# Minus the maxima as a seed in PSUM in place of a fourth product

## The diff under test

From the second block on, the first unit of every block (7 of 16 units of a chunk) gets no fourth product. Instead ScalarE writes minus the maxima, with the right-hand bias added where it applies, to the unit's PSUM tensor, and TensorE's three products add to what stands there. ScalarE reads a tile `m_all` (128 x 2 x 512) that holds the row on all partitions. The DMA queue of SP fills it once for each chunk: `m_row` goes to DRAM, and comes back to 128 partitions. The seed is queued on ScalarE right behind the block's two exponentials, and TensorE waits for it ahead of the unit's products.

```diff
@@ -80,6 +80,12 @@
 NEARS = len(NEAR_UNITS)
 
 RIGHTS = sum(1 for kt in range(T) if right_based(CH - 1, kt))
+
+
+def seeds_to(i, c, b):
+
+
+    return (BLOCKS - 1) * (CH * i + c) + b
 
 
 def nears_to(c, u):
@@ -221,6 +227,7 @@
             return ctx.enter_context(nc.semaphore(name))
 
         g_dram = nc.dram_tensor("bias_by_distance", (H, GW), F32, kind="Internal").ap()
+        m_dram = nc.dram_tensor("minus_maxima", (2, QB), F32, kind="Internal").ap()
         xs_dram = nc.dram_tensor("sorted_tokens", (MT * P, D), F32, kind="Internal").ap()
         ys_dram = nc.dram_tensor("sorted_outputs", (MT * P, D), F32, kind="Internal").ap()
 
@@ -244,6 +251,8 @@
         q_lo = sb("q_lo", [P, S], F32R)
         m_row = [sb(f"m_row{p}", [P, QB], F32R) for p in range(2)]
         one_row = sb("one_row", [P, P], F32R)
+
+        m_all = sb("m_all", [P, 2, QB])
         v_sb = [sb(f"v_sb{p}", [P, T, P]) for p in range(2)]
         max_tables = sb("max_tables_sb", [P, 2 * TE])
         e_max = [max_tables[:, h * TE:(h + 1) * TE] for h in range(2)]
@@ -391,6 +403,10 @@
 
             return sum(1 for n in RIGHT_FORMED if n) * i + sum(1 for n in RIGHT_FORMED[:c + 1] if n)
 
+        def has_seed(u):
+
+            return u % BLOCK == 0 and u > 0
+
         def pair_of(c):
 
             return c // CH, c % CH
@@ -454,6 +470,21 @@
             sp.dma_start(xs_dram.rearrange("(j p) d -> p j d", p=P),
                          zeros[:, :].unsqueeze(1).to_broadcast([P, MT, D])).then_inc(zeros_out, 16)
 
+            def spread_row(i, c):
+
+                n = CH * i + c
+                if n:
+                    sp.wait_ge(seeded, seeds_to(i, c, 0))
+                sp.dma_start(m_dram, m_row[c % 2][0:P:HALF, :].bitcast(F32)).then_inc(row_out, 16)
+                sp.wait_ge(row_out, 16 * (n + 1))
+                sp.dma_start(m_all[:, :, :], m_dram.unsqueeze(0).to_broadcast([P, 2, QB])).then_inc(m_in, 16)
+
+            def row_done(i, c):
+                return pb_before(i, i == 0) + pb_index(pb_tasks(i == 0, i == PAIRS - 1), (MROW, c))
+
+            sp.wait_ge(front_row, 1)
+            spread_row(0, 0)
+
             for i in range(PAIRS):
                 first, last = i == 0, i == PAIRS - 1
                 if not first and not last:
@@ -461,18 +492,28 @@
                     sp.wait_ge(pb_done, pb_before(i, first) + pb_index(pb_tasks(first, last), (PROJ, -1)))
                 if not last:
                     load_wo(i + 1)
+                sp.wait_ge(pb_done, row_done(i, 1))
+                spread_row(i, 1)
                 if i + 2 < PAIRS:
                     sp.wait_ge(pb_done, pb_before(i, first) + pb_index(pb_tasks(first, last), (QRY, CH - 1)))
                     load_w(i + 2)
 
+                sp.wait_ge(pb_done, row_done(i, 2))
+                spread_row(i, 2)
                 sp.wait_ge(mcol_done, CH * (i + 1))
                 if last:
                     sp.dma_start(b2_sb[:, :, :], b2.unsqueeze(0)).then_inc(biases_in, 16)
                 else:
                     load_emax(i + 1)
+                sp.wait_ge(pb_done, row_done(i, 3))
+                spread_row(i, 3)
+                if not last:
                     sp.wait_ge(near_added, NEARS * (i + 1))
                     sp.wait_ge(exp_done, UNITS * i + T * (CH - 1) + RIGHTS)
                     load_enear(i + 1)
+                if not last:
+                    sp.wait_ge(pb_done, row_done(i, CH))
+                    spread_row(i + 1, 0)
                 if i == PAIRS - 2:
 
                     sp.wait_ge(scattered, 16 * T)
@@ -647,11 +688,14 @@
             def scores(par, c, u):
                 keys, cols = slice(u * P, (u + 1) * P), slice(c * QB, (c + 1) * QB)
                 terms = [(k_hi[par][:, keys], q_hi[:, cols]), (k_hi[par][:, keys], q_lo[:, cols]),
-                         (k_lo[par][:, keys], q_hi[:, cols]), (one_row[:, :], m_row[c % 2][:, :])]
+                         (k_lo[par][:, keys], q_hi[:, cols])]
+                if not has_seed(u):
+                    terms.append((one_row[:, :], m_row[c % 2][:, :]))
                 for n, (k, q) in enumerate(terms):
                     for h in range(2):
-                        mm = pe.matmul(sc[u % 2][:, h, :], k[rows(h), :], q[rows(h), :], start=(n == 0),
-                                       stop=(n == len(terms) - 1), tile_position=(h * HALF, 0))
+                        mm = pe.matmul(sc[u % 2][:, h, :], k[rows(h), :], q[rows(h), :],
+                                       start=(n == 0 and not has_seed(u)), stop=(n == len(terms) - 1),
+                                       skip_group_check=True, tile_position=(h * HALF, 0))
                 mm.then_inc(scores_ready, 1)
 
             def values(vpar, c, u):
@@ -826,7 +870,9 @@
                                     pe.wait_ge(pb_done, pb_before(i, first) + pb_index(pbt, (MROW, c)))
                                 else:
                                     pe.wait_ge(pb_done, pb_before(i, first))
-                            if not (first and c == 0 and u < 2):
+                            if has_seed(u):
+                                pe.wait_ge(seeded, seeds_to(i, c, b))
+                            elif not (first and c == 0 and u < 2):
 
                                 pe.wait_ge(exp_done, n - 1)
                             scores(par, c, u)
@@ -968,11 +1014,25 @@
                     act.wait_ge(probs_used, n + 1 - RING)
                     act.wait_ge(p_summed, n + 1)
                 p, s = ring(T * c + u), sc[u % 2]
-                if right_based(c, key_tile(u)):
+                if right_based(c, key_tile(u)) and not has_seed(u):
                     act.activation(p[:, 0, :], s[:, 0, :], ACT.Exp, bias=near_right[0])
                     act.activation(p[:, 1, :], s[:, 1, :], ACT.Exp, bias=near_right[1]).then_inc(exp_done, 1)
                 else:
                     act.activation(p[:, :, :], s[:, :, :], ACT.Exp).then_inc(exp_done, 1)
+
+            def seed(i, c, b):
+
+                u = BLOCK * b
+                if b == 1:
+                    act.wait_ge(m_in, 16 * (CH * i + c + 1))
+
+                act.wait_ge(exp_done, UNITS * i + T * c + u - 1)
+                if right_based(c, key_tile(u)):
+                    for h in range(2):
+                        a = act.activation(sc[0][:, h, :], m_all[:, h, :], ACT.Identity, bias=near_right[h])
+                else:
+                    a = act.activation(sc[0][:, :, :], m_all[:, :, :], ACT.Copy)
+                a.then_inc(seeded, 1)
 
             def store(count):
                 act.wait_ge(probs_used, T * count)
@@ -992,6 +1052,8 @@
                     for b in range(BLOCKS):
                         exponential(i, first, c, BLOCK * b)
                         exponential(i, first, c, BLOCK * b + 1)
+                        if b + 1 < BLOCKS:
+                            seed(i, c, b + 1)
                         if (c, b) in rights:
                             further, chunk, formed = rights[c, b]
                             act.wait_ge(emax_in, 32 * (i + further + 1))
```

More of the change, by code:

```diff
@@ L330, in build @@
         front_row = sem("front_row")
+        row_out = sem("row_out")
+        m_in = sem("m_in")
+        seeded = sem("seeded")
         scores_ready = sem("scores_ready")
```

## The program it belongs to

```python
q, k, v = heads(xn @ Wq), heads(xn @ Wk), heads(xn @ Wv)     # 16 heads of 64, 2048 tokens
scores = jnp.einsum('bhqd,bhkd->bhqk', q, k)
scores = scores + rel_emb[buckets].transpose(2, 0, 1)[None]  # bias by distance
attn = jax.nn.softmax(scores.astype(jnp.float32), axis=-1)
out = jnp.einsum('bhqk,bhkd->bhqd', attn, v)
attention = out.transpose(0, 2, 1, 3).reshape(B, S, H * Dh) @ Wo
```

## The kernel as it stood

| | before |
| --- | --- |
| time, median of 3 runs | 1489.94 us (1484.79 to 1490.91) |
| the profiled execution's own time | 1490.72 us |
| span of the profiled execution | 1488.8 us |
| TensorE matmul busy | 1425.3 us (96%) |
| TensorE busy from 150 to 1300 us | 1144.69 of 1150 us, granted clock 1.00 |
| ScalarE busy | 697.4 us (47%) |
| VectorE busy | 876.7 us (59%) |
| GpSimd busy | 1180.3 us (79%) |
| chain of waits: share of TensorE | 93% |

### One profiled run, no edit

The page is one execution under the profiler, slowest core; times in us unless marked ns, Lnnn a source line. Parts: engine busy times, 40 slices in busy tenths (PEclk is TensorE's granted clock), DMA queues, the critical chain, the costliest instruction groups (busy, mean ns, idle before and its releaser), DMA issues.

```text
span 1488.8 us, 29073 instructions
## 1 busy us (share of the span) xinstructions
PE 1425.3 (96%) x10501; PEld 817.3 (55%) x10502; DVE 876.7 (59%) x1889; ACT 697.4 (47%) x1103; POOL 1180.3 (79%) x538
## 2 busy tenths in 40 slices
PE   6899999999999999999999999999999999998991
PEld 3545555555555555555555555555555555554781
DVE  8676656666666656666576656666676666650111
ACT  2454445554455445445554445444554455443330
POOL 0489999988888878888888878898888889897004
PEclk9899999999999999999999999999999999998555
DMA  6000100001000100001000100000000300010342
GB/s 164 0 5 13 42 29 5 7 1 54 1 8 2 54 3 4 6 18 38 1 8 2 54 3 4 6 33 23 1 3 2 105 2 1 1 30 0 92 124 68
DMA packets 42235, 37.83 MB, mean 25 GB/s; under 512 B 7313, under 2 KB 38417, under 8 KB 42098
## 3 DMA queue, kind: packets, MB, share of 16 engines
q1 hardware_dynamic: 41074, 33.89, 7.5%
q0 software_dynamic: 1024, 2.10, 0.5%
HBM read 29.93 MB, written 6.05 MB: 24 GB/s over the span
## 4 chain that ended last, share of the span: by engine, by line
PE 93%; DVE 2%; POOL 2%; issue 1%; ACT 1%; DMA 0%; SPq 0%; POOLq 0%; ACTq 0%; DVEq 0%
PE sc L653 32%; PE ob L659 30%; PE mb L636 11%; PE pb L620 4%; PE pb L668 2%; PE pb L676 2%; PE pb L685 2%; PE pb L629 2%; PE sc L868 2%; PE pb L644 1%; PE ob L880 1%; PE pb L880 1%; POOL xs L588 1%; POOL p_sum L566 1%; PE ob L877 1%
## 5 line engine op out<-in xcount | busy, mean ns | idle before, releaser
L566 POOL TENSOR_TENSOR p_sum<-p_sum,probs 128x1024 f32<-128x1024 f32 x448 | 1066.6, 2381 | 106.2 <-ACT probs L973 57.2
L1155 DVE TENSOR_REDUCE mx<-mb 128x2 f32<-128x1024 f32 x331 | 404.7, 1223 | 233.0 <-PE mb L636 232.8
L659 PE MATMUL ob<-probs,v_sb 128*64 128x512 f32 x2048 | 487.9, 597 | 0.0
L975 ACT ACTIVATE probs<-sc 128x1024 f32<-128x1024 f32 x256 | 248.6, 1023 | 337.9 <-PE sc L653 196.0
L1160 DVE CUSTOM_DVE_ANT_0 mb<-mb,max_tables_sb 128x512 f32<-128x512 f32 x346 | 232.6, 710 | 156.3 <-issue 156.3
L972 ACT ACTIVATE probs<-sc,e_near 128x512 f32<-128x512 f32 x256 | 176.1, 688 | 300.9 <-PE sc L653 196.9
L659 PEld LDWEIGHTS ob<-probs,v_sb 128*64 128x64 f32 x2048 | 134.8, 137 | 199.7 <-issue 187.9
L636 PE MATMUL mb<-k_hi,q_hi 64*128 64x512 f32 x1008 | 229.3, 449 | 14.2 <-issue 5.2
L636 PEld LDWEIGHTS mb<-k_hi,q_hi 64*128 64x128 f32 x1008 | 95.3, 185 | 236.6 <-issue 150.5
L653 PE MATMUL sc<-q_hi,k_hi 64*128 64x512 f32 x1024 | 205.2, 396 | 0.0
L653 PE MATMUL sc<-q_lo,k_hi 64*128 64x512 f32 x1024 | 204.1, 394 | 0.0
(11 more groups left out here) (124 smaller groups left out, 897.4 us busy)
## 6 DMA issues: line engine op xcount, KB each, us to landing
max_tables_sb<-bias_by_distance SPq DMA_DIRECT2D x16, 576.0 KB, 4.5
w_sb<-in_L_ffn_w SPq DMA_DIRECT2D x58, 128.0 KB, 2.1
e_near<-bias_by_distance SPq DMA_DIRECT2D x16, 384.0 KB, 4.2
sorted_tokens<-zeros SPq DMA_DIRECT2D x1, 1856.0 KB, 11.6
sorted_outputs<-xs SPq DMA_DIRECT2D x7, 256.0 KB, 2.4
y<-in_L_attn_hidden_states SPq DMA_DIRECT2D x4, 256.0 KB, 3.3
out<-y SPq DMA_DIRECT2D x1, 1024.0 KB, 4.5
wqkv<-in_L_attn_Wk SPq DMA_DIRECT2D x8, 64.0 KB, 2.0
```

The lines of the kernel that those rows point to most:

```text
L566: pool.tensor_tensor(s[:, :, :], s[:, :, :], ring(r)[:, :, :], ALU.add).then_inc(p_summed, 1)
L659: mm = pe.matmul(ob[rows(h), :], v_sb[vpar][:, u, rows(h)], ring(T * c + u)[:, h, :], start=(u == 0), stop=(u == T - 1), tile_position=(0, ...
L975: act.activation(p[:, :, :], s[:, :, :], ACT.Exp).then_inc(exp_done, 1)
L1155: dve.tensor_reduce(mx[c % 2][:, :, at, b], bank[:, :, :], AX.X, ALU.max).then_inc(mb_done, 1)
```

## Timing with the edit

| | before | after |
| --- | --- | --- |
| time, median | 1490.25 us (4 runs, 1484.79 to 1490.91) | 1523.38 us (4 runs, 1521.37 to 1525.49) |
| span of the profiled execution | 1488.8 us | 1519.5 us |
| TensorE matmul busy | 1425.3 us | 1404.5 us |
| ScalarE busy | 697.4 us | 908.1 us |
| chain of waits: TensorE, ScalarE, DMA | 93%, 1%, 0% | 58%, 12%, 7% |

A forecast was written before the change was run, and what follows sets the result against it. The prediction took TensorE to bound the kernel around the change: 1490 - 52 (products saved) + 106 (chunk-start idling) + 14 (fourth chunks) + 10 (near blocks) + 27 (clock) = 1595 us, range 1545 to 1645.

The forecast's parts named there:

- TensorE bounds the kernel before: In the middle of the kernel TensorE is busy almost without a gap, so what it saves or waits reaches the end.
- 52 us saved: Dropping one pair of products in 7 of 16 units, 224 units at 0.23 us each, saves 52 us.
- 106 us of idle TensorE at the chunks' starts: At each chunk's first seed, row transfers and seed take 7.9 us against 4.6 available: 3.3 us idle in 32 chunks.
- 14 us for the fourth chunks: In the fourth chunk of seven pairs the spread also follows 1.15 MB of table loads: 2 us each, 14 in all.
- 10 us, for near blocks: Seeds after a chunk's first mostly fit; 10 us added where VectorE's addition delays the second exponential in near blocks.
- 27 us for the clock: Idle stretches at chunk starts lower TensorE's granted clock: 1.7 us on about half of the chunks, 27 us.
- The other way out: If both transfers take about 3 us, the first seed is timely, nothing idles: about 1445 us; faster by over 0.5%: 0.06.

## Afterwards

### Why the prediction was wrong

**Main cause.** The direction was right, the size was not: forecast 1595 us (1545 to 1645), measured 1523.38. (A seed is ScalarE's copy of minus the maxima to PSUM, ahead of TensorE's products; each of the 8 pairs of heads has 4 chunks of queries, and each chunk 16 units, of which 7 are seeded.) The loss of 33 us is made of three measured parts: leaving the product out gains 39 us (1449.56 against 1488.86); ScalarE's seeds, read from a constant tile with no transfers at all, lose 53 us (1502.73 against 1449.56); waiting for the row's way through DRAM loses 21 us (1523.38 against 1502.73). So the main cause is the seeds' 1.03 to 1.30 us in ScalarE's queue between the exponentials and the copies that others wait for: by the distances between TensorE's groups, about 24 of the 53 us stand ahead of seeded units and 22 ahead of the products for the maxima, whose bank VectorE frees late. With seeds of half the length, and no transfers, the kernel took 1468.07 us, which gives back 35 of the 53.

**Right: TensorE bounds the kernel before.** With the product dropped and nothing else changed the time fell by 39 us.

**Mis-sized: 52 us saved.** The price of 0.23 us a pair was right (53 us go within the scores), but about 13 us came back between scores, maxima and the tasks in the bank `pb`. Why is not shown: TensorE's waits for VectorE's maxima are 7.9 us in the whole span, where the kernel before shows 6.5.

**Failed: 106 us of idle TensorE at the chunks' starts, 3.3 in each of 32.** This is the step that put the time out of the range. Measured: 4.36 us in four chunks, about 35 us in all. It failed twice. The way from the row's end to the seeded unit was put at 7.9 us and took 6.67 (the small transfer 1.56 between issues, the spread 3.6 in the median and not 4.3). And the chunk that was read, the second of a pair, is the worst. In the kernel before, 4.6 us pass there from the row's end to TensorE's start on unit 2, but 5.8 in each of the other three (in the next chunk, from 794.89 to 800.67). In the second chunk VectorE still adds a bias near the end of the chunk ahead, and the row ends 0.2 us ahead of unit 0 and not 1.4. So in the changed kernel the second chunk loses 1.87 us where the other three lose 0.75, 0.75 and 0.99. Half of the 35 us is not even the transfers': with a constant tile 2.21 us of the 4.36 remain. A likely reason, not tested by itself: the chunk's first block has no task in `pb` and is only 4.4 us long in the kernel before, against 5.25 for most others, so ScalarE's two exponentials and the seed don't fit in it. The mechanism itself holds: with the first seeded unit of each chunk given its product back, the kernel took 1494.92 us, 28 less.

**Failed: 14 us for the fourth chunks, whose spread follows 1.15 MB of tables.** In the fourth chunk the first seeded unit starts 1.33 us behind the maxima's product ahead of it, with the transfers and without them (0.34 in the kernel before). VectorE's bias addition delays the exponentials there, and the spread is in by then: in the fourth chunk that starts at 856.82 us it was issued at 857.00 and landed 3.6 us later, and the seed started at 861.18, right behind the exponentials. Traffic costs nothing: the two transfers added to the kernel before, with no reader, gave 1487.97 against 1488.86 us.

**Missed: seeds that are in time for their own unit and late for others.** The prediction gave all seeds inside a chunk 10 us, for near blocks. Waits ahead of those units are about that (0.92 us for each pair of heads, 7 us). But 3.5 us for each pair of heads, 28 us in all, stand ahead of the maxima's products: the seed delays ScalarE's copies such as `k_hi`, that delays VectorE, and that TensorE. The prediction asked only whether the seed comes in time, not what stands behind it in the queue. With the seed behind the copies those waits went and others came: 1511.61 us.

**Failed: 27 us for the clock, a fall in about half of the 32 chunks.** Behind the waits at the chunks' starts it fell once. Windows of the changed kernel around two of these waits (stretch, its length, busy us and instructions of PE, PEld, DVE, ACT and POOL, and then the granted clock, third from the end):

```profile
776.00:779.00 3.00, 1.16 (x8) 0.67 (x8) 1.40 (x6) 1.82 (x3) 2.12 (x1) 1.00 0.05 22
778.00:783.00 5.00, 4.54 (x28) 2.28 (x28) 1.48 (x8) 4.46 (x8) 2.48 (x2) 1.00 0.00 0
...
1275.00:1280.00 5.00, 5.00 (x32) 2.47 (x30) 2.85 (x12) 2.72 (x5) 4.67 (x3) 1.00 0.25 103
1280.00:1285.00 5.00, 3.04 (x16) 2.44 (x16) 1.40 (x6) 2.84 (x4) 1.63 (x2) 0.69 0.01 2
```

And TensorE's rows behind the second wait, the longest for a seed in this kernel:

```profile
1281.99 0.80 PE L696 MATMUL sc<-q_hi,k_hi 64*128 64x512 f32 x2 [1.97 <-ACT sc L1032]
1282.59 0.63 PE L696 MATMUL sc<-q_lo,k_hi 64*128 64x512 f32 x2
1283.01 0.63 PE L696 MATMUL sc<-q_hi,k_lo 64*128 64x512 f32 x2
```

After 1.84 us of idle time TensorE runs on at 1.00, that is 2.4 GHz. After 1.97 us the granted clock of the stretch is 0.69 and pairs start 0.42 us apart and not 0.23, so it ran at the lower level, 1.2 GHz, for a time; the two units take 3.15 us to the next product in place of 1.74 (862.28 to 864.02), so this one fall cost 1.4 us. So the mechanism that was forecast exists, but it came once and not sixteen times. The kernel before has such falls in its middle too, behind two stretches in which TensorE waited 2.73 and 2.50 us for nothing that the profile shows: 0.73 from 550 to 555 us and 0.66 from 880 to 885. With the product dropped there are 2.7 us of such waits in place of 5.2 and no such fall, so a few of the 39 us may be theirs and not the product's.

**The other way out, about 1445 us if both transfers together took only about 3 us, would not have come either.** With no transfers at all and the seeds kept, the kernel took 1502.73 us; 1449.56 needed the seeds gone as well.

The parts in sum: -39 for the product, +53 for the seeds' time on ScalarE, +21 for the transfers' latency, 0 for traffic: +35, against +33 measured directly. This is no check of its own, as each part is the difference between the times of two kernels that follow each other in a row; the 2 us left over are mostly the kernel before, 1488.86 us beside these runs and 1490.25 beside the changed one.

### What to carry to other kernels

Work moved from the busiest engine to an idle one has two prices: whether it is ready for its own reader, and by how much it delays everything behind it in that engine's queue, and through a second in-order engine even the busiest one. Look at what follows the insertion point and who waits for it; 47% busy says nothing of that. When one period of a loop is read as typical, look at one of each kind: here the four chunks lost from 0.75 to 1.87 us, and the one read was the worst.

### What the runs showed of the hardware that was not expected

- ScalarE from SBUF to PSUM takes as long for a plain copy of 128 x 1024 float32 (1.03 us) as for an exponential from PSUM (1.02 us); a seed costs ScalarE over four times the 0.23 us that it saves TensorE.
- A row of 4 KB sent out to DRAM was followed by the next issue 1.56 us later, and 512 KB read back to 128 partitions from those 4 KB landed in 3.6 us, less than the 4.3 us of the 384 KB of tables in the same kernel.
- After a wait TensorE's next pair of products starts 0.33 us behind the first (778.46 to 778.79) in place of 0.23, so this stop cost 0.1 us beyond the idle time that the profile shows.
- TensorE's granted clock can fall on one short wait amid dense work: after 1.97 us of idle time the next products ran at 1.2 GHz for 3 us, while seven like waits of 1.45 to 1.84 us at the same place of the other pairs of heads left it at 1.00.
